# Reordering one layer's instruction lists and moving small VectorE work in a three-layer perceiver kernel

### Which function is being tuned?

```python
def xattn(q, k, v):                  # 16 heads of 32, causal, over the first 32 context rows
    qh, kh, vh = heads(q @ Wq + bq), heads(k @ Wk + bk), heads(v @ Wv + bv)
    attn = softmax(where(causal, qh @ kh.T / sqrt(32), -inf))
    return (attn @ vh) @ Wo + bo

def spectral(x):                     # the "spectral stage"
    w = heads(x @ Wqkv.T)            # b, h, n, d
    wn = w / maximum(sqrt(sum(w * w, over n)), 1e-12)
    Pi = softmax(sum(wn * wn, over d) * temp, over heads)
    dots = einsum('bhn,bhnd->bhd', Pi / (sum(Pi, over n) + 1e-8), w * w)
    out = -(w * Pi) * (1 / (1 + dots))
    return out @ Wout.T + bout

def switch_head(x):                  # 8 heads of 128, 8 experts, 2 chosen per token and head
    gate_v, gate_o = top2_gates(x @ sel_v.T), top2_gates(x @ sel_o.T)
    q, k = x @ q_w, x @ k_w
    v = sum over e of gate_v * (x @ v_w[h, e])
    ctx = softmax(q @ k.T / sqrt(128)) @ v
    return sum over h, e of gate_o * (ctx @ o_w[h, e])

x = x + xattn(layernorm(x), ctx, ctx)
x = x + spectral(layernorm(x))
x = x + switch_head(layernorm(x))
```

### What does the change do?

Four edits. The part of ORDER from the second half's spectral work to the first half's output product is rearranged. GpSimd writes the low parts of weights as four operations instead of one. VectorE's work on the tile experts and the output gates moves in step 1 from value tile 8 to the first two query/key evictions. In the last head the second half of the output weights' high and low parts comes later (ScalarE tile 14 instead of 2; VectorE round 4 instead of 1), the gated products come in another order, and TensorE waits for that half only at expert 4 of the first last tile.

```diff
--- before.py
+++ after.py
@@ -69,11 +69,11 @@
 st111 wo12 ws00 wc00 ns00 w01 res012 st112 wo13 ws01 wc01 ns01 w02 res013 st113 var11 lx11 w03 ws02 rs11 wc02
 ns02 n110 n111 x110 b110 ws03 x111 xh110 b111 ns03 n112 xl110 inv0 n113 x112 b112 xh111 x113 xh112 b113 xl111
 lg0 xh113 xl112 wc03 xl113 w10 lm0 le0 me0 pt0 ws10 w11 pc0 ns10 wc10 pl0 pu0 ps0 ws11 pb00 wc11 ns11 w12 pse0
-pq00 pk00 pr00 pw00 pb01 ws12 w13 pq01 wc12 ns12 pk01 pr01 pw01 pb02 ws13 pb03 pq02 wc13 ns13 pk02 pq03 pw02
-inv1 pk03 pw03 pr03 lg1 pr02 co0 lm1 z01 z00 le1 me1 zh00 z03 zh01 zl00 pt1 z02 pc1 zl01 zh02 pl1 zh03 zl02 pb10
-pu1 pb11 pq10 ps1 zl03 pk10 pb12 pse1 wout00 pw10 pq11 pr10 pk11 pq12 pw11 pr11 pb13 pk12 wout01 pr12 pw12 pq13
-res100 pk13 pr13 pw13 st200 wout02 co1 res101 z11 z10 z13 wout03 st201 zh10 z12 zh11 zl10 zh12 res102 zh13 zl11
-st202 zl12 res103 zl13 st203 wout10 var20 lx20 rs20 wout11 res110 n200 st210 n201 x200 res111 x201 n203 st211
+pq00 pk00 pr00 pw00 pb01 ws12 w13 pq01 wc12 ns12 pk01 pr01 pw01 pb02 ws13 pb03 pq02 wc13 ns13 pk02 inv1 pq03
+pw02 pk03 pw03 pr03 lg1 pr02 co0 lm1 z01 le1 me1 z00 pt1 pc1 z02 z03 pl1 zh00 zh01 zl00 zl01 zh02 zh03 zl02 pb10
+pu1 pb11 pq10 ps1 zl03 pk10 pb12 pse1 pb13 pw10 pq11 pk11 wout00 pq12 pk12 pw11 pr10 pq13 pk13 wout01 pw12 pr11
+pw13 pr12 pr13 res100 co1 wout02 z11 z10 z13 res101 z12 zh10 zh11 zl10 wout03 zh12 zl11 zh13 zl12 st200 res102
+zl13 st201 wout10 res103 st202 st203 var20 lx20 rs20 wout11 res110 n200 st210 n201 x200 res111 x201 n203 st211
 wout12 xh201 n202 xl201 xh200 xl200 x203 res112 x202 xh203 st212 wout13 xh202 xl203 xl202 gl0 res113 st213 var21
 lx21 qk0 sg0 rs21 qk2 n212 rt00 eqk0 n213 x212 xv00 eqk2 n211 xh212 rt01 x213 x211 xh213 xv02 n210 xh211 x210
 xl212 xv01 xh210 xl213 xl210 xl211 rt02 sl0 gl1 gz0 tv00 sg1 tv02 qk1 tv01 xv03 rt10 eqk1 xv10 tv03 xv12 tv10
@@ -604,7 +604,9 @@
                     pool.wait_ge(w_scaled, rank("sc", "vs")["sc", i] + 1)
                 else:
                     pool.wait_ge(w_hi[name], 1)
-                pool.tensor_tensor(hl[1], src, hl[0], ALU.subtract).then_inc(w_lo[name], 1)
+                for k in range(KD):
+                    last = pool.tensor_tensor(hl[1][:, k], src[:, k], hl[0][:, k], ALU.subtract)
+                last.then_inc(w_lo[name], 1)
 
             def value_weights_low(part):
 
@@ -613,8 +615,10 @@
                 c = part - 1
                 pool.wait_ge(w_scaled, rank("sc", "vs")["vs", part] + 1)
                 pool.wait_ge(vw_lo, part)
-                pool.tensor_tensor(v_hl[1][:, c].rearrange("p k n -> p (k n)"), stage_v[:, c],
-                                   v_hl[0][:, c].rearrange("p k n -> p (k n)"), ALU.subtract).then_inc(vw_lo, 1)
+                staged = stage_v[:, c].rearrange("p (k n) -> p k n", k=KD)
+                for k in range(KD):
+                    last = pool.tensor_tensor(v_hl[1][:, c, k], staged[:, k], v_hl[0][:, c, k], ALU.subtract)
+                last.then_inc(vw_lo, 1)
 
             def bias(k, f, t):
 
@@ -989,11 +993,11 @@
                         take_out(h - 1, j)
                     if j == 2:
                         take_context(h, 1)
-                    if last and j == 2:
+                    if last and j == 14:
                         act.wait_ge(acc_ready, acc_at("xv", h, 2 * NT - 1) + 1)
                         out_weights_high(h, o_hl_last, 1)
-                    if last and j in (6, 12, 16, 20):
-                        gated_high((6, 12, 16, 20).index(j))
+                    if last and j in (6, 10, 18, 22):
+                        gated_high((6, 10, 18, 22).index(j))
                     if j == 6 and not last:
                         next_weights(h, 2)
 
@@ -1452,6 +1456,10 @@
                     place_back(h - 2)
                 for m in range(4):
                     take_qk(h, m)
+                    if first and m == 0:
+                        tile_experts()
+                    if first and m == 1:
+                        output_gates()
                 for n in range(2 * NT):
                     if n % TH == 0 and n < NT:
                         dve.wait_ge(ctx_ready, ctx_at(h - 1, n // TH) + 1)
@@ -1466,9 +1474,6 @@
                         turn_head(h)
                     if n == 7 and not last:
                         place_rows(h)
-                    if n == 8 and first:
-                        tile_experts()
-                        output_gates()
                     if 8 <= n < 8 + SG:
                         sorted_low(h - 1, n - 8)
                     if not first and n in (8, 11, 14, 15):
@@ -1479,13 +1484,17 @@
                     if 4 * i + 3 < OT:
                         take_out(h - 1, 4 * i + 3)
                     if last:
-                        if i in (0, 2, 3, 4):
-                            if i:
-                                gated_low(i - 2)
-                            gate_context(max(i - 1, 0))
-                        if i == 1:
+                        if i < 2:
+                            gate_context(i)
+                        elif i < 4:
+                            gated_low(i - 2)
+                        if i == 3:
+                            gate_context(2)
+                        if i == 4:
                             out_weights_low(h, o_hl_last, 1)
                         if i == 5:
+                            gated_low(2)
+                            gate_context(3)
                             gated_low(3)
                             for t in range(TH, NT):
                                 add_rows(h - 2, t)
@@ -1888,6 +1897,8 @@
                 pe.wait_ge(gated_lo, t + 1)
                 bank = accb(acc_bank("qk", t))
                 for e in range(E):
+                    if t == 0 and e == EC:
+                        pe.wait_ge(ow_lo, 2 * FH)
                     for a, b in ((0, 0), (0, 1), (1, 0)):
                         last = pe.matmul(bank[:, :], gated[a][t % 4][:, e, :], o_hl_last[b][:, e, :],
                                          start=(e == 0 and (a, b) == (0, 0)), stop=(e == E - 1 and a == 1))
@@ -1929,7 +1940,7 @@
             with pe.Fori(2, FH - 1) as h:
                 step(h)
             step(FH - 1)
-            pe.wait_ge(ow_lo, 2 * FH)
+            pe.wait_ge(ow_lo, 2 * FH - 1)
             for t in range(NT):
                 last_output(t)
```

### What did one profiled run look like?

How to read it: one execution, slowest core, us unless ns; L and a number is a source line. 1 busy time by engine, 2 the same in 40 slices (tenths; PEclk the granted TensorE clock), 3 DMA queues, 4 the chain that set the end, 5 groups by cost and what they waited for, 6 DMA issues and landing times.

```text
span 856.2 us, 17119 instructions
## 1 busy us (share of the span) xinstructions
PE 800.5 (93%) x6549; PEld 397.5 (46%) x6550; DVE 607.3 (71%) x1194; ACT 298.4 (35%) x408; POOL 353.4 (41%) x367
## 2 busy tenths in 40 slices
PE   6889969868988997999999999999999999999898
PEld 2445444433644443544544554454454455445443
DVE  4523664587797677548786886887788687688896
ACT  5833743533602112421351242134135223231710
POOL 2532461232006350463283357428427534751053
PEclk9999979968999999999999999999999999999999
DMA  9330115000000333397288649819846962984676
GB/s 335 133 150 4 41 38 175 1 2 0 2 2 0 110 100 133 119 351 278 77 289 306 221 145 357 297 39 343 296 158 233 344 240 98 362 283 153 240 241 194
DMA packets 56216, 147.45 MB, mean 172 GB/s; under 512 B 7680, under 2 KB 10816, under 8 KB 54112
## 3 DMA queue, kind: packets, MB, share of 16 engines
q1 hardware_dynamic: 43040, 108.91, 35.5%
q0 software_dynamic: 12544, 36.71, 13.0%
q10 hardware_dynamic: 576, 1.05, 0.4%
HBM read 93.40 MB, written 53.25 MB: 171 GB/s over the span
## 4 chain that ended last, share of the span: by engine, by line
PE 81%; DVE 11%; DMA 3%; issue 3%; ACT 1%; SPq 0%; ACTq 0%; DVEq 0%
PE bank L1566 57%; PE bank L1878 9%; PE bank L1892 5%; DVE r_w L1395 2%; DMA outs_dram<-r_mid 2%; PE bank L1859 2%; PE bank L1843 2%; PE bank L1608 1%; DMA r_v<-qk_t 1%; PE bank L1654 1%; PE bank L1638 1%; PE bank L1672 1%; PE bank L1828 1%; PE bank L1717 1%; ACT r_mid L959 1%
## 5 line engine op out<-in xcount | busy, mean ns | idle before, releaser
L1566 PE MATMUL bank<-r_split,xt_split 128*128 128x512 f16 x1536 | 344.0, 380 | 0.0
L1566 PEld LDWEIGHTS bank<-r_split,xt_split 128*128 128x128 f16 x1536 | 149.8, 98 | 168.5 <-issue 1.4
L717 POOL DMA_INDIRECT rows_dram<-r_w,r_pt x112 | 141.0, 1259 | 145.5 <-ACT r_w L945 111.9
L1395 DVE SCALAR_TENSOR_TENSOR r_w<-bank,gate_h,r_w 128x128 f32<-128x128 f32 x448 | 156.8, 350 | 48.9 <-PE bank L1566 35.2
L730 POOL DMA_INDIRECT r_qk<-outs_dram,r_pt x112 | 113.2, 1010 | 93.7 <-DVE r_pt L1439 46.9
L1878 PE MATMUL bank<-r_w,r_mid 128*128 x483 | 107.2, 379 | 4.0 <-ACT r_w L959 2.3
L1566 PE MATMUL bank<-xt_split,r_v 128*128 128x512 f16 x384 | 84.6, 379 | 2.1 <-DVE r_w L1395 1.2
L1878 PEld LDWEIGHTS bank<-r_w,r_mid 128*128 128x128 f16 x483 | 47.2, 98 | 60.2 <-issue 9.0
L1566 PE MATMUL bank<-r_w,xt_split 128*128 128x512 f16 (+1 forms) x288 | 56.0, 354 | 4.5 <-issue 3.5
L1566 PEld LDWEIGHTS bank<-xt_split,r_v 128*128 128x128 f16 x384 | 37.0, 98 | 48.3 <-ACT r_mid L959 3.1
L926 ACT ACTIVATE r_w<-r_stage 128x2048 f16<-128x2048 f32 x14 | 26.0, 1902 | 82.5 <-DMA r_stage<-o_w 82.5
(11 more groups left out here) (213 smaller groups left out, 969.6 us busy)
## 6 DMA issues: line engine op xcount, KB each, us to landing
outs_dram<-r_w SPq DMA_DIRECT2D x42, 512.0 KB, 4.2
outs_dram<-r_mid SPq DMA_DIRECT2D x35, 512.0 KB, 4.2
r_stage<-v_w SPq DMA_DIRECT2D x8, 2048.0 KB
r_stage<-o_w SPq DMA_DIRECT2D x8, 2048.0 KB
r_v<-qk_t SPq DMA_DIRECT2D x8, 512.0 KB, 9.3
r_v<-gate_dram SPq DMA_DIRECT2D x8, 512.0 KB, 6.8
xres<-x SPq DMA_DIRECT2D x2, 1024.0 KB, 12.3
out<-xres SPq DMA_DIRECT2D x8, 256.0 KB, 3.4
```

The costliest lines, as they stand in the source:

```text
L717: pool.indirect_dma_start(rows_dram, bass.IndirectOffsetOnAxis(ap=pos_now[:, n:n + 1], axis=0), ctx_rows[:, t, :], None).then_inc(rows_sca ...
L1395: ins = dve.scalar_tensor_tensor(out=v, in0=part, scalar=scale, in1=v, op0=ALU.mult, op1=ALU.add)
L1566: last = pe.matmul(bank[:, 0:width], stat(a, k), mov(b, k), start=(k == 0 and (a, b) == (0, 0)), stop=(k == KD - 1 and a == 1))
```

### How long did it take before?

| | |
|---|---|
| median of 3 runs | 858.17 us (856.62 to 860.32) |
| profiled execution | 857.92 us, span 856.2 us |
| TensorE busy (PE) | 800.5 us, 93% |
| VectorE busy (DVE) | 607.3 us, 71% |
| ScalarE (ACT), GpSimd (POOL) busy | 298.4 us, 353.4 us |
| mean granted TensorE clock | 0.972 |

### What was predicted before the run?

The prediction took TensorE, busy for 93% of the span, to bound the kernel. Its terms, 3 + 5 + 1.2, about 9 us of 858.2, gave 849.2 us, range 845.5 to 854.5.

### Faster or slower?

New time over old: 0.9958, so close to no change.

The kernel after takes 854.35 us (median of 6 runs, 851.6 to 857.08), the kernel before 857.87 us (6 runs). The ratio is 0.9958 with an interval of 0.9941 to 0.9975: 3.5 us less, where about 9 us were forecast. The profiled execution of after took 857.08 us and is the slowest of its six, 2.7 us above their median, so its span (854.9 us against 856.2) shows less of the gain than the times do. Later readings compare stretches that start from a common event.

What follows compares the result with a forecast made beforehand.

Steps and rivals of the forecast that it cites:

- TensorE bounds the kernel: Whole kernel: TensorE is busy for 93% of the span, so only its idle or lowered-clock stretches can pay.
- the new list: Spectral stage: removes a 3.14 us wait and 1.1 us of lowered clock, delays the first projection 1 us; net 3 us.
- 6.2 us of VectorE's work: Step 1: tile experts and output gates fit between the first query and key evictions, where VectorE mostly waits for TensorE.
- The 4.4 us of idle time in step 1: Step 1: TensorE's 4.4 us idle and about 0.6 us of clock come back, 5 us.
- The last head: Last head: the output weights' low part, moved to the last tiles, stalls no eviction; gain 1 to 1.5 us.
- GpSimd's low parts in four pieces: GpSimd: same elements, a few tenths more overhead, not on the chain; counted as 0.
- The way to the other side: Late first-half projection and ScalarE's high part stalling last tiles eat all gains, about 860 us; slower by over 0.5%: 0.04.

### Why was the prediction wrong: the list brought nothing, the pieces cost?

The measured time is 3.5 us below that of before (854.35 us, ratio 0.9958, 0.9941 to 0.9975), where 9 us were forecast; the median lies just inside the upper edge of the forecast range. The main cause of the gain is the move of VectorE's work on the tile experts and output gates, in the first expert head step (step 1), which alone gave 854.47 us (0.9951); the later output weights of the last head alone gave 856.04 us (0.9971). The main causes of the shortfall are two: the reordered list alone gave 857.73 us (0.9999) where 3 us were counted, and GpSimd's low parts of weights in four pieces, counted as nothing, alone gave 860.47 us (1.0022) and, taken out of the changed kernel, 851.48 us (0.9922).

- **TensorE bounds the kernel, and a shorter idle stretch reaches the end.** Right: with the loads of the next head's value weights and of its query and key weights swapped, step 1 was 3.6 us shorter and the kernel 0.35%, 3.0 us (0.1 to 0.6%).
- **In the spectral stage the new list should take away a 3.14 us wait for the second half's low parts and 1.1 us of lowered clock, and cost 1 us ahead of it, net about 3 us, which should reach the end as the gaps behind are small.** The last part of this step failed. The wait fell to 0.77 us and the clock in 205 to 210 us rose from 0.78 to 1.00, but the first half's projection started 1.8 us later, not 1 us: one more spread product stands ahead of it, at half clock, and its bank waits 0.45 us for one more copy of ScalarE. Even so the second half's projection ended 1.9 to 2.6 us earlier, as it took 5.34 us instead of 7.03. But the gain was counted as if nothing followed. The next layer's norm came 0.9 us later than before, as VectorE does the statistics behind the mixed values, and the transposes that need it waited 1.33 us anew. At the router logits 0.2 to 0.8 us were left, and in the time none that can be told from nothing (ratio 0.9999, 0.9983 to 1.0015).
- **6.2 us of VectorE's work should fit between the first query and key evictions.** Right: TensorE starts the first value products without waiting for them.
- **The 4.4 us of idle time in step 1 and 0.6 us of clock should come back, 5 us.** Nearly the right size, but in part by luck. The 4.4 us were the part of a 5.42 us wait that lies in 330 to 350 us, and all of it was to go. With this move alone the time fell by 4.2 us (2.7 to 5.7) and step 1 by 3.1 us. But the waits fell only from 5.42 to 3.81 us, 1.6 us. Behind VectorE's work stood a second wait that it had hidden: ScalarE can't take the sorted rows before the next head's query and key weights have landed, whose load is queued behind 2 MB of value weights. Another was made by the move itself: the load of the sorted rows is issued 1.3 us later. The other 1.5 us came from the clock: behind the shorter wait it stayed at 1.00 in 330 to 350 us, with the move alone and in the changed kernel without GpSimd's pieces, but not in the profile of the whole change (0.91); the four profiles with the old place had 0.91 once and 0.83 three times. With the two loads swapped as well, the second wait was gone and step 1 took 75.58 us instead of 79.15 (81.08 before the change).
- **The last head, with the second half of its output weights split later, should give 1 to 1.5 us.** The trace has it at 1.2 to 1.5 us (102.86 us from the last scores to the end before, 101.35 to 101.68 in the profiles with this edit); the times of this edit alone say 2.5 us (1.4 to 3.6). TensorE's idle time between 800 and 810 us fell from 2.4 to 0.9 us. The mechanism was right, and the size was right or somewhat low.
- **GpSimd's low parts in four pieces should cost a few tenths, off the chain, so nothing.** This step failed: the term was put at nothing and measured 1.9 us (0.2 to 3.6). A part takes 4.5 us instead of 4.08, and one of them is on the chain: TensorE waited 1.17 us for the low part of the context's second half in the kernel before, and 1.41 us with four pieces. With sixteen pieces the kernel took 867.39 us, 1.14% more. There TensorE's products behind that low part start 2.0 us later and run 1.7 us longer at a lowered clock, and a small VectorE operation ahead of the last turned probabilities and the next norm lasts 4.86 us instead of 2.52 beside GpSimd's pieces. For four pieces the cost is shown by the times only; no place in the trace was found for more than 0.8 us of it, and with the pieces in one part of the edit only (858.47 and 858.65 us, both 1.0006) it was too small to be measured. Where it falls stays open.
- **The way to the other side: a projection delayed by several us at half clock, and ScalarE's moved high part stalling the last tiles.** Neither came: the delay was 1.8 us, and the last head became shorter.

The lengths of step 1, from its scores to those of step 2, with the two waits of its transposes (for the load of the rows; for VectorE) and the mean clock in 330 to 350 us:

| kernel | step 1, us | wait for rows | wait for VectorE | clock |
|---|---|---|---|---|
| before | 81.08 | none | 5.42 | 0.91 |
| list alone | 81.80 | none | 5.43 | 0.83 |
| last head alone | 83.65 | none | 5.42 | 0.83 |
| pieces alone | 83.63 | none | 5.43 | 0.83 |
| tile experts and output gates moved, alone | 77.97 | 1.58 | 2.23 | 1.00 |
| after | 79.15 | 1.15 | 2.22 | 0.91 |
| after, without pieces | 77.84 | 1.34 | 2.23 | 1.00 |
| after, loads swapped | 75.58 | 1.43 | none | 1.00 |

The first four have the same waits there and differ by 2.6 us, through the clock. Behind the 5.4 us wait the next twelve products take 3.81 us in the kernel before and 4.33 to 4.56 us in the other three. The two at 83.6 us also have a clock of 0.83 in 370 to 380 us, where the others have 1.00: 48 products take 12.2 us there instead of 10.5. So single profiles of these kernels can differ by as much as the edits are worth.

### What carries over to other kernels?

When a wait is taken away, look at what each engine in the chain behind it was doing at that moment: ScalarE's wait, hidden behind VectorE's 6 us, was there in the trace of before (it waited for those weights until 328.92 us, just when TensorE was about to stop), and a swap of two load instructions then gave 3.0 us more (0.1 to 0.6% of the time). Work moved ahead of one consumer is work moved behind another, so a reordered list is priced from the next layer's first need, not from the wait that it removes. And splitting an operation costs its engine time for each further piece (0.14 us here), which is not free where somebody waits for the result: TensorE's 1.17 us wait for such a part stood in the trace of before.

### What did the runs show of the hardware?

VectorE and GpSimd hold each other up. In the kernel before a tiny VectorE operation lasts until GpSimd's low part ends:

```profile
115.10 4.06 POOL L616 TENSOR_TENSOR r_split<-r_stage,r_split 128x2048 f16<-128x2048 f32 x1
116.66 2.52 DVE L1074 TENSOR_SCALAR var<-mv 128x4 f32<-128x4 f32 x1
119.09 0.70 DVE L1147 STREAM_TRANSPOSE r_att<-r_p 128x512 f32<-128x512 f32 x1
```

With the pieces alone, it is free sooner:

```profile
116.05 4.50 POOL L620 TENSOR_TENSOR r_split<-r_stage,r_split 128x512 f16<-128x512 f32 x4
117.18 1.16 DVE L1078 TENSOR_SCALAR var<-mv 128x4 f32<-128x4 f32 x1
```

So four pieces shorten the hold by 1.4 us, but TensorE's last value products start only 0.1 us earlier (122.67 us against 122.76); what holds them, the trace does not show. Sixteen pieces do not shorten it: the same operation took 4.86 us, through a 1.1 us operation of GpSimd and some ten pieces of 0.4 us, where elsewhere in the kernel before (at 207.51 us, with GpSimd idle) it takes 0.17 us. The other direction is the late rows of step 1. GpSimd and VectorE in the kernel after:

```profile
294.62 0.97 POOL L721 DMA_INDIRECT rows_dram<-r_w,r_pt  x1 [0.30 <-issue]
295.89 1.82 POOL L721 DMA_INDIRECT rows_dram<-r_w,r_pt  x1 [0.30 <-issue]
298.02 0.96 POOL L721 DMA_INDIRECT rows_dram<-r_w,r_pt  x1 [0.30 <-issue]
```

```profile
295.14 1.74 DVE L1317 TENSOR_TENSOR r_qk<-r_qk,tiles 1x1536 f32<-1x1536 f32 x1
296.91 1.74 DVE L1320 TENSOR_REDUCE r_qk<-r_qk 1x192 f32<-1x1536 f32 x1
```

The scatter under VectorE's moved work takes 1.82 us instead of 0.96, and a later one, which meets a low part of VectorE's in both kernels, 2.55 us instead of 2.18. Each of the three ends 0.83 to 0.84 us after VectorE's operation. The two lengthenings are nearly all of the delay: in the four profiles with the moved work the load of the rows is issued 9.76 to 9.78 us after the scores of step 1, and 8.51 us in the four with the old place. The Trainium skill, in the section Key points of the GPSIMD Engine Reference, says that GpSimd shares its SBUF interfaces with VectorE, with contention against VectorE instructions that have two SBUF inputs or run in a 2-port mode. The tile experts' comparison has two SBUF inputs, and the 1.82 us agree; in which mode the small operation at 116.66 us ran, no run here shows.

The granted clock falls behind a wait in some executions and not in others. Behind waits of 2.2 us the clock in 330 to 350 us was 1.00 in two profiles and 0.91 in one: the next twelve products took 2.75 us in the two and 3.92 us in the third. Behind waits of 5.4 us it fell in all four profiles of the table above, to 0.91 in one and 0.83 in three, and the twelve products took 3.81 to 4.56 us.
